# The four-expert relu sum of a chained convolution kernel: other row groups, the edge rows as hinges, and a new split over the engines

## The chip, the cores and the metric

One core of a Trainium2 chip runs the whole program. The metric is the time of one execution on the device, in microseconds, as the median of several runs. In the profile PE is TensorE's matmul, PEld its weight load, DVE is VectorE, ACT is ScalarE, POOL is GpSimd, SP issues DMAs.

## What is computed

The input x is 4 images of 32 channels, 64 x 64 pixels, float32. Four layers follow each other, each as x + f(norm(x)), where norm takes mean and variance over the pixels of one channel of one image. Layer 0 is a convolution with per-pixel weights, layer 1 a convolution with bilinear taps, layer 2 four experts, layer 3 two 3x3 convolutions. The change lies in the end of layer 2:

```python
for e in range(E):                       # four experts
    g = _gate(x, gk1[e], gk2[e])         # keeps 16 blocks of 4 x 4 pixels, zero elsewhere
    y = _conv(g, w1[e], stride=1, pad=1) + b1[e][None, :, None, None]
    y = jax.nn.relu(_bn(y, gamma1[e], beta1[e]))
    y = _conv(y, w2[e], stride=1, pad=1) + b2[e][None, :, None, None]
    y = _bn(y, gamma2[e], beta2[e])
    y = jax.nn.relu(y + x)
    out = out + y
return out
```

The gate is a softmax over a single channel, so all its values are equal and the 16 blocks kept are the first 16, the top four rows of the image. So an expert's second convolution differs from pixel to pixel only in the first rows and along the image's border; inside, it is one constant per expert and channel. The sum over the experts of relu(y + x) is then: inside the image, four relus of x plus a constant; in the top rows, the bottom row and the two edge columns, four relus of x plus a value per pixel or per column.

## The kernel before

The program holds x as the tile X, 128 partitions (4 images x 32 channels) x 4096 pixels, and works through the layers in one straight program per engine. Each engine has its own instruction list, in the order in which it stands in the code; engines wait for each other on counted semaphores. Nothing is reordered by a scheduler. A matmul, relu or addition waits until the semaphores that are named ahead of it have reached their counts, and everything behind it on its engine waits with it.

The stretch that the change touches runs so:

- TensorE finishes the second masked convolution (line 1049) into the banks ps0 to ps3, one bank per expert, eight rows of pixels each (seven differing ones, and one that stands for the bottom row). VectorE takes statistics of the banks (lines 1353 to 1362), ScalarE moves the banks into the tile Z (line 836). TensorE issues fillers (line 971), matmuls whose result nobody reads, two records each.
- TensorE averages the statistics over the images (lines 1056 to 1061). VectorE copies the averages (QO line 1369, QS line 1375), GpSimd takes powers (lines 706, 709), VectorE forms ZE, the constant of each expert and channel (line 1380).
- The inside of the image goes in eight groups of rows, `RELU_ROWS`. For each group TensorE copies the normalized image U (part of the tile UB) once for each image b into a bank of its own, with the 32 channels of that image repeated for the four experts (`copy_experts`, line 1079). A copy uses a quarter of TensorE's rows, so four copies fill it. VectorE turns copy b = 0 into relu(copy + ZE) in the tile RE (`relu_share`, line 1389), ScalarE the copies 1 to 3 (line 844). TensorE sums RE over the experts (line 1092) into bank ps2 or ps3, and VectorE adds that to X (line 1422). The copies go round six banks, so the copy numbered n waits for the relu of copy n - 6. RE has two buffers: the relus of group i wait for the sums of group i - 2.
- The edge rows: VectorE forms Z x scale + U for each expert (`edge_rows`, lines 1398 and 1399, in two pieces), ScalarE its relu (line 848), GpSimd adds the four and adds them to X (lines 732 to 739). The edge columns are GpSimd's alone (lines 719 to 730).
- VectorE takes statistics of the eight strips of X (`stats3`, line 1393), the aggregate MV (line 1149), GpSimd the power (line 529), VectorE and ScalarE write the normalized image IMG (lines 1432 and 851), and TensorE starts the first convolution of layer 3 (line 1108). Between the last addition and that convolution TensorE issues nine fillers, seven behind the last addition and two behind the coefficients:

```python
            pe.wait_ge(x3_rows_done, N_RELU)
            fill(7)
            pe.wait_ge(coef_ready, 2)
            fill(2)
```

These four lines are the same in both kernels.

Of the kernel before, what the change touches and what calls it, by code (L numbers as in the profile page):

```python
# [96 lines left out]
def build(nc, x, w0, pw, cw, w1, w2a, w2b, w3a, w3b, par, out):  # L97
    ctx = ExitStack()
    with ctx:
# [100 lines left out]
        ZC = sb("ZC", [P, NE, 2])[0]  # L200
# [4 lines left out]
        EC = sb("EC", [P, NE, H - 7, 2])[0]  # L205
# [89 lines left out]
        edge_rows_step = sem("edge_rows_step")  # L295
        edge_rows_relu = sem("edge_rows_relu")
# [198 lines left out]
        def _(gp):  # L495
# [202 lines left out]
            for i, s in enumerate((SROW, SROW2)):  # L698
# [12 lines left out]
            step(gp.tensor_tensor(Q2[:, 5, :], RSQ[:, 1:1 + NE], PAR[:, G2:G2 + NE], ALU.mult))  # L711
            gp.wait_ge(mean_ready, 1)
            step(gp.tensor_tensor(Q2[:, 6, :], N4[:, 2, :], Q2[:, 5, :], ALU.mult))
            gp.tensor_tensor(Q2[:, 6, :], Q2[:, 6, :], PAR[:, BE2:BE2 + NE], ALU.add).then_inc(bn2_ready, 1)
            gp.wait_ge(norm2_done, 1)
            edge = lambda m: m[:, 6 * W:(H - 1) * W].rearrange("p (r c) -> p r c", c=W)[:, :, 0:W:W - 1]

            sides = Z[:, :, 6 * W:7 * W:W - 1]
            step(gp.tensor_tensor(ZC[:, :, :], sides, Q2[:, 5, :].rearrange("p (e a) -> p e a", a=1).broadcast_to([P, NE, 2]), ALU.mult))
            step(gp.tensor_tensor(ZC[:, :, :], ZC[:, :, :], Q2[:, 6, :].rearrange("p (e a) -> p e a", a=1).broadcast_to([P, NE, 2]), ALU.add))  # L720
            gp.tensor_tensor(EC[:, :, :, :], edge(U).rearrange("p (a r) c -> p a r c", a=1).broadcast_to([P, NE, H - 7, 2]),
                             ZC[:, :, :].rearrange("p e (a c) -> p e a c", a=1).broadcast_to([P, NE, H - 7, 2]), ALU.add).then_inc(edge_cols_step, 1)
# [8 lines left out]
            gp.wait_ge(edge_rows_relu, 2)  # L731
            gp.tensor_tensor(T2[2][:, 0:7 * W], T2[2][:, 0:7 * W], T2[3][:, 0:7 * W], ALU.add).then_inc(edge_sum_step, 1)
            gp.wait_ge(edge_rows_relu, 4)
            gp.tensor_tensor(T2[0][:, 0:7 * W], T2[0][:, 0:7 * W], T2[1][:, 0:7 * W], ALU.add).then_inc(edge_sum_step, 1)
# [3 lines left out]
            gp.tensor_tensor(X[:, 0:6 * W], X[:, 0:6 * W], T2[0][:, 0:6 * W], ALU.add).then_inc(edge_rows_added, 1)  # L738
            gp.tensor_tensor(X[:, (H - 1) * W:PIX], X[:, (H - 1) * W:PIX], T2[0][:, 6 * W:7 * W], ALU.add).then_inc(edge_rows_added, 1)
# [7 lines left out]
        def _(act):  # L747
# [69 lines left out]
            act.activation(U[:, :], X[:, :], ACT.Identity, bias=NMR[:, 0:1], scale=RS[:, 0:1]).then_inc(norm2_done, 1)  # L817
            act.wait_ge(w3_summed, 1)
# [14 lines left out]
            for e in range(NE):  # L833
                if e == 2:
                    act.wait_ge(two_counted, 1)
                act.activation(Z[:, e, :], ps[e][:, :], ACT.Copy).then_inc(raw_z_copied, 1)
            act.wait_ge(z_by_expert, 1)
            for i in range(N_RELU):
# [6 lines left out]
                if 1 <= i < 1 + NE:  # L845
                    e = Z_ORDER[i - 1]
                    act.wait_ge(edge_rows_step, i)
                    act.activation(T2[e][:, 0:7 * W], T2[e][:, 0:7 * W], ACT.Relu, bias=Q2[:, 6, e:e + 1]).then_inc(edge_rows_relu, 1)
# [26 lines left out]
        def _(pe):  # L875
# [177 lines left out]
            fill(6)  # L1053
            pe.wait_ge(bn_input_ready, 2)
            for e in range(NE):
                pe.matmul(ps[4][32 * e:32 * e + 32, 0:2], AVG[:, 0, :], D2[:, :, e], start=True, stop=False)
            for e in range(NE):
                ins = pe.matmul(ps[4][32 * e:32 * e + 32, 1:2], AVG[:, 0, :], M2[:, e, 1:2], start=False, stop=True)
            ins.then_inc(averaged, 1)
            pe.matmul(ps[5][:, 0:2 * NE], AVG[:, :, :], D2[:, :, :].rearrange("p i e -> p (i e)"), start=True, stop=False)  # L1060
            pe.matmul(ps[5][:, NE:2 * NE], AVG[:, :, :], M2[:, :, 1], start=False, stop=True).then_inc(averaged, 1)
            fill(1, 6)
            pe.wait_ge(norm2_done, 1)
            pe.wait_ge(raw_z_copied, NE)
            fill(1, 6)
            pe.wait_ge(averages_copied, 2)

            def copy_experts(i):

                a, m = relu_px(i)  # L1070
                for b in range(B):
                    uses = [n for n in range(4 * i + b) if COPY_BANKS[n] == COPY_BANKS[4 * i + b]]
# [3 lines left out]
                    elif use >= 0:  # L1076
                        pe.wait_ge(relu_by_scalar, use // B * (B - 1) + use % B)
# [424 lines left out]
```

## Time and profile before

| | |
|---|---|
| median of 3 runs | 361.35 us (361.18 to 361.45) |
| profiled execution, its own time | 362.36 us |
| its span, first to last instruction | 360.2 us |
| TensorE busy, granted clock | 95% of the span, 0.997 |
| VectorE, ScalarE, GpSimd busy | 68%, 27%, 37% |
| end of the second masked convolution | 284.5 us |
| start of the first convolution of layer 3 | 313.69 us |

All times within the program are counted from the start of the span. The stretch of the change is 284.5 to 313.7, 29 us of the 360. A row of a timeline merges instructions of one line that follow each other without a gap: its first number is the start of the first, its second the time until the end of the last, xN how many. A matmul of float32 stands as two records in the timeline, one for each of its two passes. In the chain of waits a row is a piece of the path that ended last: its start, its length, and what held the path.

### The profile page before, as it was taken

How to read it: one execution, taken by the hardware profiler on the slowest of the kernel's cores; microseconds unless marked ns; L12 is line 12 of the kernel's file. 1: busy time of each engine (PE TensorE's matmuls, PEld its weight loads, DVE VectorE, ACT ScalarE, POOL GpSimd, SP SyncE). 2: the span in 40 equal slices, each digit the busy share in tenths (PEclk: the TensorE clock that was granted, in tenths of full speed). 3: DMA queues.
4: the chain of work that ended last, by engine and by line, in shares of the span. 5: the costliest groups of instructions: out<-in, count | busy, mean ns of one | idle time of the engine just before them, and what ended most of it. 6: DMA issues, size and time to landing. Idle time of an engine off the chain costs nothing.

```text
span 360.2 us, 13105 instructions
## 1 busy us (share of the span) xinstructions
PE 343.7 (95%) x5868; PEld 278.8 (77%) x5868; DVE 244.6 (68%) x374; ACT 96.0 (27%) x213; POOL 131.6 (37%) x280
## 2 busy tenths in 40 slices
PE   4999999999999999999999999899999999799994
PEld 3567899999999999999999999533376632455672
DVE  4684878888879789888888798734334379802262
ACT  1462002504225025034231050100051269332200
POOL 3538766849888250060141000318020075000001
PEclk9999999999999999999999999999999999999998
DMA  7913000000201203003013733342000000031023
GB/s 239 227 41 97 6 3 2 5 2 24 68 4 31 61 2 77 16 15 77 2 41 92 160 67 83 74 103 61 2 2 2 2 4 0 0 87 42 4 90 149
DMA packets 11688, 18.55 MB, mean 51 GB/s; under 512 B 3760, under 2 KB 4272, under 8 KB 11504
## 3 DMA queue, kind: packets, MB, share of 16 engines
q1 hardware_dynamic: 11056, 16.66, 18.5%
q8 instruction: 46, 0.75, 0.9%
q10 hardware_dynamic: 576, 1.05, 0.8%
q14 instruction: 10, 0.08, 0.1%
HBM read 6.13 MB, written 2.10 MB: 23 GB/s over the span
## 4 chain that ended last, share of the span: by engine, by line
PE 87%; DVE 6%; DMA 2%; issue 1%; POOL 1%; ACT 1%; POOLq 0%; SPq 0%; DVEq 0%; ACTq 0%
PE ps L899 55%; PE ps L1008 8%; PE ps L1108 6%; PE ps L1133 5%; PE ps L1049 3%; PE ps L1079 2%; DMA X<-in_x 2%; PE ps L953 2%; PE ps L1092 1%; PE ps L1039 1%; PE ps L971 1%; DVE UB L1162 1%; DVE ST L1393 1%; PE ps L965 1%; POOL RS L529 0%
## 5 line engine op out<-in xcount | busy, mean ns | idle before, releaser
L899 PE MATMUL ps<-WHI,HI 32*128 32x512 f32 x1152 | 147.5, 385 | 0.5 <-DVE PQ L1166 0.5
L899 PE MATMUL ps<-WHI,LO 32*128 32x512 f32 x1152 | 147.5, 385 | 0.0
L899 PE MATMUL ps<-WLO,HI 32*128 32x512 f32 x1152 | 146.7, 384 | 0.0
L899 PEld LDWEIGHTS ps<-WHI,HI 32*128 32x128 f32 x1152 | 131.3, 183 | 1.2 <-DVE PQ L1166 0.6
L899 PEld LDWEIGHTS ps<-WHI,LO 32*128 32x128 f32 x1152 | 130.8, 183 | 1.5 <-issue 1.0
L899 PEld LDWEIGHTS ps<-WLO,HI 32*128 32x128 f32 x1152 | 131.0, 183 | 0.8
L1196 DVE TENSOR_TENSOR PROD<-ps,PT 128x512 f32<-128x512 f32 x128 | 85.1, 683 | 27.6 <-PE ps L899 27.6
L1204 DVE TENSOR_REDUCE RED<-PROD 128x64 f32<-128x1024 f32 x64 | 78.1, 1220 | 2.2
L548 POOL TENSOR_TENSOR LO<-UB,HI 128x630 fp32r<-128x630 f32 (+1 forms) x24 | 34.8, 1476 | 62.8 <-ACT HI L757 54.7
L793 ACT ACTIVATE SUMS<-TURN 32x128 f32<-32x128 f32 x112 | 34.5, 308 | 52.9 <-DVE TURN L1212 51.7
L757 ACT ACTIVATE HI<-UB 128x630 fp32r<-128x630 f32 (+1 forms) x24 | 15.8, 723 | 92.4 <-PE ps L899 83.9
L1008 PE MATMUL ps<-SK,W 128*32 128x512 f32 x256 | 27.7, 592 | 0.3 <-ACT W L813 0.3
L1008 PEld LDWEIGHTS ps<-SK,W 128*32 128x32 f32 x256 | 9.8, 110 | 16.9 <-issue 16.9
L971 PE MATMUL ps<-REPL,ONE 128*128 128x256 f32 x86 | 20.9, 388 | 1.4 <-DVE X L1422 1.4
L1108 PE MATMUL ps<-IMG,W 32*32 32x512 f32 x576 | 19.9, 597 | 0.5 <-DVE IMG L1432 0.5
L971 PEld LDWEIGHTS ps<-REPL,ONE 128*128 128x128 f32 x86 | 15.6, 191 | 5.8 <-issue 2.1
L536 POOL TENSOR_TENSOR X<-X,SUMS 128x512 f32<-128x512 f32 x7 | 9.1, 1300 | 29.5 <-ACT SUMS L793 29.5
L1133 PE MATMUL ps<-HQ,W 32*32 32x512 f32 x576 | 19.7, 596 | 0.0
L1108 PEld LDWEIGHTS ps<-IMG,W 32*32 32x32 f32 x576 | 11.5, 103 | 8.3 <-issue 5.2
L743 POOL TENSOR_TENSOR OT<-T,X 128x512 f32<-128x512 f32 x1 | 1.3, 1271 | 43.9 <-ACT T L871 43.9
L1133 PEld LDWEIGHTS ps<-HQ,W 32*32 32x32 f32 x576 | 12.8, 103 | 5.4 <-issue 0.8
L1271 DVE SCALAR_TENSOR_TENSOR X<-ps,CON,X 128x512 f32<-128x512 f32 x8 | 6.0, 752 | 13.5 <-PE ps L1008 12.5
(261 smaller groups left out, 314.9 us busy)
## 6 DMA issues: line engine op xcount, KB each, us to landing
SK<-X SPq DMA_DIRECT2D x104, 64.0 KB, 2.0
RA<-in_w SPq DMA_DIRECT2D x12, 192.0 KB, 5.5
out_x<-OT SPq DMA_DIRECT2D x8, 256.0 KB, 2.1
SK<-X SPq DMA_DIRECT2D x4, 384.0 KB, 6.2
YQ<-IMG SPq DMA_DIRECT2D x16, 66.0 KB, 2.4
X<-in_x ACTq DMA_DIRECT2D x4, 256.0 KB, 5.7
X<-in_x SPq DMA_DIRECT2D x4, 256.0 KB, 5.4
W2A<-in_w2a SPq DMA_DIRECT2D x4, 144.0 KB, 2.5
```

The lines of the kernel that those rows point to most:

```text
L536: gp.tensor_tensor(xs, xs, SUMS[k % 2][:, :], ALU.add).then_inc(x1_done, 1)
L548: gp.tensor_tensor(strip_copy(LO, s, dx), strip_rows(s, dx), strip_copy(HI, s, dx).bitcast(F32), ALU.subtract).then_inc(lo_done, 1)
L757: act.activation(strip_copy(HI, s, dx), strip_rows(s, dx), ACT.Copy).then_inc(hi_done, 1)
L793: ins = act.activation(to, TURN[k % 2][32 * i:32 * i + 32, :, b, :].rearrange("p (h r) c -> p h r c", h=2), ACT.Copy)
L899: ins = pe.matmul(product_bank(n), strip_pixels(m, b, g, tap), wt[32 * b:32 * b + 32, tap, :], start=(i == 0), stop=(i == PROD_TAPS - 1))
L971: pe.matmul(ps[bank][:, 0:2 * P], ONE[:, :], REPL[:, :, :].rearrange("p (a b) c -> p a (b c)", a=1).broadcast_to([P, 2, P]), start=True, s ...
L1008: ins = pe.matmul(ps[k % 4][32 * b:32 * b + 32, :], W4[:, b, y, :], SK[:, b, a:a + CH], start=(y == 0), stop=(y == 3))
L1049: ins = pe.matmul(ps[e][32 * b:32 * b + 32, :], W2B[p, t, :], rows(HP[p, b, :], t % 3, CROWS, t // 3), start=(t == 0), stop=(t == TAPS - 1))
L1108: ins = pe.matmul(ps[4 * h + b][32 * q:32 * q + 32, :], W3[p, 0, t, :], rows(IMG[p, :], QR * q + CR * h + t % 3, CR, t // 3), start=(t == ...
L1133: ins = pe.matmul(ps[4 * n + q][32 * b:32 * b + 32, :], W3[p, 1, t, :], rows(HQ[p, b, :], CR * h + t % 3, CR, t // 3), start=(n == 0 and t ...
L1196: ve.tensor_tensor(by_expert(PROD[b // 2][:, b % 2 * CH:(b % 2 + 1) * CH]), by_expert(product_bank(n)), para.broadcast_to([P, C, E0]), ALU ...
L1204: ve.tensor_reduce(RED[:, g % RING, 64 * h:64 * h + 64], by_expert(PROD[h][:, :]), AX.X, ALU.add).then_inc(sum_done, 1)
```

## The change

- `RELU_ROWS` is now seven groups of eight rows each, rows 7 to 62; before it was six of eight rows, one of seven and one of two. Row 6 and the rows above it, and row 63, are the edge rows.
- ScalarE does all relus of the copies except three: numbers 0, 3 and 24 are VectorE's (`BY_VECTOR`).
- The edge rows: UB has a row ahead of the image in which ScalarE now writes the normalized bottom row, and ScalarE moves each bank into Z in two pieces, bottom row first. So one VectorE operation on 512 elements (`shift_edge_rows`) does an expert. The relu is written as a hinge, max(a, n) with n = minus the offset, with the offset added up at the end. Experts 0 and 1 are added to X by VectorE in one operation a piece (`hinge_edge_rows`: max, then add), experts 2 and 3 by GpSimd in the tile `half`. ScalarE's relus of the edge rows are gone.
- TensorE's copies of groups 0 and 1 stand ahead of the point where ZE is ready, one to three at a time, with fillers between them. The averages go to the banks ps7 and ps1.
- The statistics of X are nine: seven groups, the 7 edge rows, the bottom row.

Core of the diff (in after, line numbers are 12 to 48 higher from ScalarE's part on):

```diff
-RELU_ROWS = ((8, 16), (16, 24), (24, 32), (32, 40), (40, 48), (48, 56), (56, H - 1), (6, 8))
+RELU_ROWS = tuple((7 + CR * i, 7 + CR * (i + 1)) for i in range(7))
 N_RELU = len(RELU_ROWS)
-Z_ORDER = (2, 3, 0, 1)
-COPY_BANKS = (4, 5, 6, 7, 0, 1) * 6
+BY_VECTOR = (0, 3, 24)
+COPY_BANKS = (4, 5, 6, 0, 7, 1) * 5
...
+            half = OT[0]
+            gp.wait_ge(edge_rows_shifted, 1)
+            gp.tensor_scalar(half[:, :], T2[2][:, :], NZ[:, 2, 2:3], NZS[:, 0:1], ALU.max, ALU.subtract).then_inc(edge_sum_step, 1)
+            gp.wait_ge(edge_rows_shifted, 2)
+            gp.tensor_scalar(T2[3][:, :], T2[3][:, :], NZ[:, 3, 2:3], None, ALU.max).then_inc(edge_sum_step, 1)
             gp.wait_ge(edge_sum_step, 2)
-            gp.tensor_tensor(T2[0][:, 0:7 * W], T2[0][:, 0:7 * W], T2[2][:, 0:7 * W], ALU.add).then_inc(edge_sum_step, 1)
+            gp.tensor_tensor(half[:, :], half[:, :], T2[3][:, :], ALU.add).then_inc(edge_sum_step, 1)
             gp.wait_ge(edge_sum_step, 3)
...
             act.activation(U[:, :], X[:, :], ACT.Identity, bias=NMR[:, 0:1], scale=RS[:, 0:1]).then_inc(norm2_done, 1)
+            act.activation(UB[:, 0:W], X[:, PIX - W:PIX], ACT.Identity, bias=NMR[:, 0:1], scale=RS[:, 0:1]).then_inc(norm2_done, 1)
...
-                act.activation(Z[:, e, :], ps[e][:, :], ACT.Copy).then_inc(raw_z_copied, 1)
+                act.activation(Z[:, e, W:CH], ps[e][:, 0:7 * W], ACT.Copy).then_inc(raw_z_copied, 1)
+                act.activation(Z[:, e, 0:W], ps[e][:, 7 * W:CH], ACT.Copy).then_inc(raw_z_copied, 1)
...
-                for b in range(1, B):
+                for b in range(B):
+                    if B * i + b in BY_VECTOR:
+                        continue
...
-            fill(6)
+            pe.wait_ge(norm2_done, 2)
+            copy_experts(0, 0, 3)
+            fill(2)
+            pe.wait_ge(raw_z_copied, 2)
+            copy_experts(0, 3, 4)
+            fill(1)
+            pe.wait_ge(raw_z_copied, 4)
             pe.wait_ge(bn_input_ready, 2)
...
+            pe.wait_ge(raw_z_copied, 2 * NE)
+            fill(1, 2)
+            pe.wait_ge(averages_copied, 1)
+            copy_experts(1, 0, 1)
+            fill(1, 2)
             pe.wait_ge(averages_copied, 2)
...
+            copy_experts(1, 1, 2)
+            fill(2, 2)
+            copy_experts(1, 2, 4)
+            fill(1, 2)
...
+            def shift_edge_rows(e):
+
+                ve.scalar_tensor_tensor(T2[e][:, :], Z[:, e, :], Q2[:, 5, e:e + 1], UB[:, 0:CH], ALU.mult, ALU.add).then_inc(edge_rows_shifted, 1)
...
+                for at, part in ((slice(0, 7 * W), slice(W, CH)), (slice((H - 1) * W, PIX), slice(0, W))):
+                    ve.scalar_tensor_tensor(X[:, at], T2[e][:, part], NZ[:, e, 2:3], X[:, at], ALU.max, ALU.add).then_inc(edge_rows_half, 1)
```

TensorE between the second masked convolution and the first sum. Before, L971 is a filler, L1056 to L1061 the averages, L1079 a copy, L1092 a sum:

```order
L1049 MATMUL ps<-HP,W2B 32x512 x143
L971 MATMUL ps<-REPL,ONE 128x256 x6
L1056 MATMUL ps<-D_128,AVG 32x2 [waits bn_input_ready]
L1056 MATMUL ps<-D_128,AVG 32x2 x3
L1058 MATMUL ps<-M_139,AVG 32x1 x4
L1060 MATMUL ps<-D_128,AVG 128x8
L1061 MATMUL ps<-M_139,AVG 128x4
L971 MATMUL ps<-REPL,ONE 128x256
L971 MATMUL ps<-REPL,ONE 128x256 [waits raw_z_copied,norm2_done]
L1079 MATMUL ps<-UB,REPL 128x512 [waits averages_copied]
L1079 MATMUL ps<-UB,REPL 128x512 x5
L1079 MATMUL ps<-UB,REPL 128x512 [waits relu_by_vector]
```

The two copies that wait for a relu close the second group; the first sum follows them.

TensorE in the changed kernel, from the masked convolution to the averages (L983 is a filler, L1081 a copy, L1092 the first of the averages):

```order
L1061 MATMUL ps<-HP,W2B 32x512 x143
L1081 MATMUL ps<-UB,REPL 128x512 [waits norm2_done]
L1081 MATMUL ps<-UB,REPL 128x512 x2
L983 MATMUL ps<-REPL,ONE 128x256 x2
L1081 MATMUL ps<-UB,REPL 128x512 [waits raw_z_copied]
L983 MATMUL ps<-REPL,ONE 128x256
L1092 MATMUL ps<-D_128,AVG 32x2 [waits bn_input_ready,raw_z_copied]
```

The four copies of group 0 and three fillers stand where six fillers stood.

TensorE in the changed kernel, from the end of the averages to the first sum (L1097 ends the averages, L1119 is a sum):

```order
L1097 MATMUL ps<-M_140,AVG 128x4
L983 MATMUL ps<-REPL,ONE 128x256 [waits raw_z_copied]
L1081 MATMUL ps<-UB,REPL 128x512 [waits averages_copied]
L983 MATMUL ps<-REPL,ONE 128x256
L1081 MATMUL ps<-UB,REPL 128x512 [waits averages_copied]
L983 MATMUL ps<-REPL,ONE 128x256 x2
L1081 MATMUL ps<-UB,REPL 128x512 [waits relu_by_vector]
L1081 MATMUL ps<-UB,REPL 128x512 [waits relu_by_scalar]
L983 MATMUL ps<-REPL,ONE 128x256
L1119 MATMUL ps<-RE_116,REPL 32x512 [waits relu_by_scalar,relu_by_vector]
```

The four copies of group 1 stand between five fillers; before, they followed the copies of group 0 without anything between.

VectorE at the end of the stage, before (L1422 is an addition to X, L1389 a relu, L1393 a statistic, L1149 the aggregate):

```order
L1422 TENSOR_TENSOR X<-ps,X 128x8x62 [waits experts_summed]
L1389 TENSOR_SCALAR RE_117<-ps,ZE 128x128 [waits experts_summed,experts_copied]
L1393 BN_STATS ST<-X 128x6 [waits x3_rows_done]
L1422 TENSOR_TENSOR X<-ps,X 128x7x62 [waits experts_summed]
L1393 BN_STATS ST<-X 128x6 [waits x3_rows_done]
L1422 TENSOR_TENSOR X<-ps,X 128x2x62 [waits experts_summed]
L1393 BN_STATS ST<-X 128x6 [waits x3_rows_done]
L1393 BN_STATS ST<-X 128x6 [waits edge_rows_added]
L1393 BN_STATS ST<-X 128x6 [waits x3_rows_done]
L1149 BN_AGGR MV<-ST 128x2 [waits vector_step]
```

Three statistics stand between the last addition and the aggregate. The same place in the changed kernel (L1433 is an addition, L1416 a relu, L1439, L1473 and L1474 statistics, L1176 the aggregate):

```order
L1416 TENSOR_SCALAR RE_116<-ps,ZE 128x512 [waits experts_summed,experts_copied]
L1433 TENSOR_TENSOR X<-ps,X 128x8x62 [waits experts_summed]
L1439 BN_STATS ST<-X 128x6 [waits x3_rows_done] x2
L1473 BN_STATS ST<-X 128x6 [waits edge_rows_added]
L1474 BN_STATS ST<-X 128x6
L1433 TENSOR_TENSOR X<-ps,X 128x8x62 [waits experts_summed]
L1439 BN_STATS ST<-X 128x6 [waits x3_rows_done]
L1176 BN_AGGR MV<-ST 128x2 [waits vector_step]
```

Four statistics stand between the last two additions, one behind the last.

## Rows read from the trace of the kernel before

**Rows 1.** The page, busy time of each engine.
```profile
PE 343.7 (95%) x5868; PEld 278.8 (77%) x5868; DVE 244.6 (68%) x374; ACT 96.0 (27%) x213; POOL 131.6 (37%) x280
```

**Rows 2.** Chain of waits, 250 to 362 us: start, length, what held it.
```profile
284.56 0.57 DVE S L1353
...
287.64 0.24 PE ps L1056 x8
...
291.42 1.38 PE ps L1079 x4
292.80 0.12 issue
292.92 1.06 PE ps L1092 x8
...
308.82 1.80 DVE ST L1393 x3
...
310.64 0.38 DVE MV L1149
...
313.69 19.90 PE ps L1108 x538
```

**Rows 3.** Timeline of TensorE: start, length, line, operation, names, shapes, records.
```profile
284.46 2.86 PE L971 MATMUL ps<-REPL,ONE 128*128 128x256 f32 x12
...
288.34 1.11 PE L971 MATMUL ps<-REPL,ONE 128*128 128x256 f32 x4
289.38 3.41 PE L1079 MATMUL ps<-UB,REPL 32*128 32x512 f32 x16
...
293.92 1.14 PE L1079 MATMUL ps<-UB,REPL 32*128 32x512 f32 x8
294.99 1.06 PE L1092 MATMUL ps<-RE,REPL 128*32 128x512 f32 x8
...
308.88 4.36 PE L971 MATMUL ps<-REPL,ONE 128*128 128x256 f32 x18 [1.39 <-DVE X L1422]
```

**Rows 4.** Timeline of ScalarE, moves out of the banks and relus.
```profile
285.76 2.08 ACT L836 ACTIVATE Z<-ps 128x512 f32<-128x512 f32 x4
290.94 3.58 ACT L844 ACTIVATE RE<-ps,ZE 128x512 f32<-128x512 f32 x6 [3.10 <-PE ps L1079]
```

**Rows 5.** Timeline of VectorE.
```profile
289.33 0.21 DVE L1380 SCALAR_TENSOR_TENSOR ZE<-RSQ,QD,OWN 128x1 f32<-128x1 f32 x1
...
294.05 0.68 DVE L1422 TENSOR_TENSOR X<-ps,X 128x496 f32<-128x496 f32 x1 [0.87 <-PE ps L1092]
295.08 0.75 DVE L1389 TENSOR_SCALAR RE<-ps,ZE 128x512 f32<-128x512 f32 x1 [0.36 <-PE ps L1079]
295.74 0.61 DVE L1398 SCALAR_TENSOR_TENSOR T<-Z,Q,UB 128x384 f32<-128x384 f32 x1
...
298.13 1.30 DVE L1398 SCALAR_TENSOR_TENSOR T<-Z,Q,UB 128x384 f32<-128x384 f32 x1
299.36 0.27 DVE L1399 SCALAR_TENSOR_TENSOR T<-Z,Q,UB 128x64 f32<-128x64 f32 x1
...
306.01 0.66 DVE L1422 TENSOR_TENSOR X<-ps,X 128x496 f32<-128x496 f32 x1
306.58 0.34 DVE L1389 TENSOR_SCALAR RE<-ps,ZE 128x128 f32<-128x128 f32 x1
...
308.74 1.87 DVE L1393 BATCH_NORM_STATS2 ST<-X 128x6 f32<-128x512 f32 x3
```

**Rows 6.** Timeline of GpSimd.
```profile
290.60 0.20 POOL L711 TENSOR_TENSOR Q<-RSQ,PAR 128x4 f32<-128x4 f32 x1
...
294.41 1.38 POOL L724 TENSOR_SCALAR EC<-EC 128x456 f32<-128x456 f32 x1
...
297.43 0.51 POOL L730 TENSOR_TENSOR X<-X,EC 128x114 f32<-128x114 f32 x1
297.88 1.14 POOL L732 TENSOR_TENSOR T<-T,T 128x448 f32<-128x448 f32 x1
...
306.10 0.33 POOL L739 TENSOR_TENSOR X<-X,T 128x64 f32<-128x64 f32 x1
```

More of the change, by code:

```diff
@@ L715, in _ @@
[L715 to L722, printed above, removed]
+            by_column = lambda m: m.rearrange("p (e a) -> p e a", a=1).broadcast_to([P, NE, 2])
@@ new lines, in _ @@
+            edge = lambda m: m[:, 7 * W:(H - 1) * W].rearrange("p (r c) -> p r c", c=W)[:, :, 0:W:W - 1]
+            gp.wait_ge(norm2_done, 2)
+            gp.tensor_tensor(EC[:, :, :, :], edge(U).rearrange("p (a r) c -> p a r c", a=1).broadcast_to([P, NE, H - 8, 2]),
+                             NZ[:, :, 0:2].rearrange("p e (a c) -> p e a c", a=1).broadcast_to([P, NE, H - 8, 2]), ALU.subtract).then_inc(edge_cols_step, 1)
+            step(gp.tensor_tensor(NZS[:, :], NZ[:, 0:2, 2], NZ[:, 2:4, 2], ALU.add))
@@ L723, in _ @@
+            gp.tensor_tensor(NZS[:, 0:1], NZS[:, 0:1], NZS[:, 1:2], ALU.add).then_inc(offsets_ready, 1)
+            gp.wait_ge(offsets_ready, 2)
             gp.wait_ge(edge_cols_step, 1)
@@ L1051, in _, with relu_done, copy_experts @@
             ins.then_inc(masked_conv2_done, 1)
-            fill(6)
+            def relu_done(use):
+                earlier = sum(use > v for v in BY_VECTOR)
+                if use in BY_VECTOR:
+                    pe.wait_ge(relu_by_vector, earlier + 1)
+                else:
+                    pe.wait_ge(relu_by_scalar, use + 1 - earlier)
+            def copy_experts(i, b0=0, b1=B):
+                a, m = relu_px(i)
+                for b in range(b0, b1):
+                    n = B * i + b
+                    if n >= 6:
+                        relu_done(n - 6)
+                    p = slice(32 * b, 32 * b + 32)
+                    pe.matmul(copy_bank(i, b)[:, 0:m], REPL[p, :, :], U[p, a:a + m], start=True, stop=True).then_inc(experts_copied, 1)
@@ L1062, in _ @@
[L1062 to L1065, printed above, removed]
-            pe.wait_ge(averages_copied, 2)
[L1068 to L1072, printed above, removed]
-                    use = uses[-1] if uses else -1
-                    if use >= 0 and use % B == 0:
-                        pe.wait_ge(relu_by_vector, use // B + 1)
-                    elif use >= 0:
-                        pe.wait_ge(relu_by_scalar, use // B * (B - 1) + use % B)
-                    p = slice(32 * b, 32 * b + 32)
-                    pe.matmul(copy_bank(i, b)[:, 0:m], REPL[p, :, :], U[p, a:a + m], start=True, stop=True).then_inc(experts_copied, 1)
@@ L1083, in _ @@
+            fill(2, 2)
+            copy_experts(1, 2, 4)
+            fill(1, 2)
             for i in range(N_RELU):
-                if i + 1 < N_RELU:
+                if 1 <= i < N_RELU - 1:
                     copy_experts(i + 1)
                 _, m = relu_px(i)
-                pe.wait_ge(relu_by_vector, i + 1)
-                pe.wait_ge(relu_by_scalar, (B - 1) * (i + 1))
+                mine = sum(v < B * i + B for v in BY_VECTOR)
+                pe.wait_ge(relu_by_vector, mine)
+                pe.wait_ge(relu_by_scalar, B * i + B - mine)
@@ new lines, in _ @@
+            for e in (2, 3):
+                shift_edge_rows(e)
+            add_rows(0)
+            for e in (0, 1):
+                shift_edge_rows(e)
+            ve.wait_ge(offsets_ready, 1)
+            hinge_edge_rows(0)
+            add_rows(1)
+            hinge_edge_rows(1)
+            add_rows(2)
+            ve.wait_ge(edge_cols_added, 1)
+            stats3(0)
+            stats3(1)
+            add_rows(3)
+            stats3(2)
+            add_rows(4)
+            stats3(3)
+            relu_share(24)
```

111 lines of the change are left out of this document (53 added, 58 removed).

## The prediction

> **What bounds the kernel now.** I read the page first: TensorE is busy 95% of the span [rows 1], but that is a share over stages, and the change touches one stage only, from the end of the masked convolutions to the start of the first convolution of the last layer. So I read next the chain of waits over that stretch [rows 2], then the timeline of each engine in it [rows 3 to 6]. The reader is to see three pieces. From 284.56 to 287.64 VectorE's statistics hold the chain; TensorE runs six fillers in that time [rows 3] and does nothing useful. From 287.64 to 292.92 come the averages, the expert norms, the first copies and their relus. From 292.92 to 308.82 copies and sums follow each other on TensorE with a period of 293.92 to 294.99 plus 1.00, about 2.07 us for a full group [rows 3], now and then stretched by ScalarE. Then VectorE works off a tail of three statistics, 308.82 to 310.62 [rows 2], and TensorE, after nine fillers, starts the next convolution at 313.69 [rows 2, 3]. From there to the end TensorE is the path, and the change leaves that part alone. So what the change is worth is how far the 313.69 moves.
>
> **Prices.** Four copies beside each other hold TensorE from 293.92 to 294.99, 1.07 us; four sums 1.00 us (issued at 292.92, the next copies at 293.92) [rows 2, 3]. A filler costs 0.44 us: six last 2.86, two last 1.11, so four more cost 1.75 [rows 3]. Two fillers take from 288.34 to 289.38 until copies can start, 1.04 us, so k fillers cost 0.43k + 0.18, the 0.18 for changing between the whole array and a quarter of it. The operation that the trace does not show is a lone copy between fillers. Its lower bound is a fourth of a group, 0.27 us, if it ran beside the fillers; the upper one is a whole group, 1.07 us. The nearest row decides: in the chain two copies, which had to wait for their banks, last 1.38 us [rows 2], no less than four. A copy is two passes, one behind the other, and four copies use four quarters side by side. I take 1.07 for one, two, three or four.
>
> **First part: TensorE before the first sum.** Now it is one row of work from 284.46, where the fillers started before [rows 3]: three copies 1.07, two fillers 1.04, a lone copy 1.07 (its bank is free by then: ScalarE starts the moves out of the banks at 285.76 and does four in 2.08 [rows 4]; each is now cut into two pieces, which I put at 0.1 us more, hidden), one filler 0.61. Sum 3.79, so 288.25. The averages were waited for until 287.64 [rows 2]; now their input is there and TensorE is late: +0.61. The averages take 0.70 (287.64 to the filler at 288.34), to 288.95. Then a filler 0.61, a copy 1.07, a filler 0.61, a copy 1.07, two fillers 1.04, two copies 1.07, a filler 0.61: 6.08, so the first sum can be issued at 295.03. Its other inputs are early: the offset ZE was there at 289.54 [rows 5], now at 290.15, and a relu takes 0.75 [rows 5], so the four relus of group 0 are done by about 292. Before, the first sum came at 292.92 [rows 2]: +2.11. The five copy steps and six filler groups are 9.87 us, with the averages 10.57; the old order had both groups of copies, side by side, and its fillers in the 8.46 us from 284.46 to 292.92.
>
> **Second part: seven groups with ScalarE's relus.** ScalarE does six relus in 3.58 us [rows 4], one of 0.69 and five steps of 0.57. It now has all four of a group, 2.28 us, where TensorE needs 2.07. A second loop is a little longer over two groups: last relu to sum 0.13 (292.80 to 292.92 [rows 2]), sum 1.00, copies to the next relu 1.16 (293.92 to 295.08 [rows 3, 5]), relus 3 x 0.57 + 0.69 = 2.40, together 4.69 for two groups. By hand: the copies of group 2 start at 296.03, its relus at 297.19; group 3 at 299.47; group 4 at max(301.75, 299.59 + 2.29) = 301.88; group 5 at 304.16; group 6 at 304.28 + 2.29 = 306.57, with three relus on ScalarE, the last done at 308.40 (VectorE's one, 306.57 to 307.31, is earlier). The sum of group 5 is issued at 304.16 + 2.40 + 0.13 = 306.69, that of group 6 at 308.53.
>
> **Third part: VectorE's tail.** A sum reaches VectorE's addition 1.13 us after its issue (292.92 to 294.05 [rows 2, 5]). Addition 5 starts at 307.82. Behind it the order puts four statistics ahead of addition 6: steps of 0.57 (306.01 to 306.58 [rows 5]) after the addition, 0.60 after each full statistic (three in 1.87 [rows 5]), 0.53 after the one of 448 (between 0.57 for 384 [rows 2] and 0.68), some 0.20 after the one of 64. So addition 6 starts at 310.32, not at the 309.66 at which its sum is there, and ends at 310.98. One statistic follows, to 311.71, and the aggregation starts at 311.74, where it started at 310.64 [rows 2]: +1.10.
>
> **Fourth part: the fillers behind it.** They wait for the last addition, start 0.06 us later (308.82 to 308.88 [rows 2, 3]) and are nine: 9 x 0.43 + 0.18 = 4.05. Before, three statistics ran after the last addition and the image was the later of the two. Now one runs, the image would allow the convolution at 311.74 + 3.05 = 314.79, and the fillers hold TensorE until 310.98 + 0.06 + 4.05 = 315.09. The next convolution starts at 315.1 in place of 313.69: **+1.4 us**.
>
> **What costs nothing.** VectorE's four two-piece edge products become four whole ones and four hinge pieces; from addition 0 (296.16) to addition 5 (307.82) it has 11.66 us for five additions 3.30, two products 1.50, hinges 1.92, four statistics 2.72 and a relu 0.74, 10.18 in all (0.75 and 0.68 are estimates from 0.61 for 384 and 0.27 for 64 [rows 5]). The cover is 1.5 us. GpSimd's chain ran from 290.60 to 297.94 [rows 6]; 0.6 later and with two small operations more it ends by about 299. Two hinges, which no row shows, lie between 1.14 (an addition of 448) and 1.38 scaled to 512, 1.55 [rows 6]; I take 1.55 each, then additions of 1.30, 1.14 and 0.33: 304.9, against a need at 309.6. Its cover is 4.7 us. The extra row of the normalized image is 0.2 us on an idle ScalarE.
>
> The profiled execution took 362.36 us, 2.16 around its span of 360.2; the runs have their median at 361.35, 1.0 lower. I add the 1.4 to the median: 362.75, given as **362.7**.
>
> **Rivals.**
> *Faster.* Lone copies run beside the fillers and cost near their lower bound. Then the first sum waits for the second relu of VectorE, about 291.9, and ScalarE sets the pace from 290.2: 22 steps of 0.57 and 0.12 end group 5 at 302.9, addition 5 at 304.2, addition 6 ends at 307.3, the fillers at 311.5: 2.2 us less, 359.2. It needs a first sum before 293.6, since 295.03 less 1.4 is break-even. For it speaks only that four copies share the array; against it the two copies in 1.38 us.
> *No change.* The changes of array shape cost less, because weights are loaded ahead. Without the 0.18 and the 0.21 of all eleven steps the first sum is 2.1 us earlier, and half of that leaves +0.35: 361.7.
> *Shared port, slower still.* In before a product of 384 took 0.61, and 1.30 when it started at 298.13 inside GpSimd's addition of 297.88 to 299.02 [rows 5, 6]: 0.69 lost. Six two-input operations of VectorE now lie between 296 and 301, beside GpSimd's column and hinge work: up to 6 x 0.69 = 4.1, of which 1.5 are covered, so addition 5 and all behind it move by up to 2.6: 365.3. It decides only from 1.5 us of blocking on. The Trainium skill (SBUF — State Buffer, "Who interferes with whom") says that a VectorE instruction with two SBUF inputs and a GpSimd instruction that reads SBUF exclude each other for a whole instruction; the 1.30 agrees with it. By that rule GpSimd can be the one that waits, too, which its 4.7 us cover.
>
> **How the numbers follow.** Forecast 0.58 (361.9 to 363.5 with ScalarE's step at 0.55 or 0.60 and the shape changes a third cheaper), no change 0.20, faster 0.14, shared port 0.08. A measurement of this kernel tells 0.2%, 0.7 us, from no change: faster below 360.6, slower above 362.1. A little of the forecast's case lies inside: faster 0.14, same 0.24, slower 0.62. The range of 360.8 to 363.6 leaves out most of the faster rival and of the port.
>
> **What the changed profile would show.** Right: averages at about 288.2, the first sum at 295 with TensorE busy without a gap before it, ScalarE's relus at 0.57 steps with gaps at groups 1 and 2, addition 6 right behind the statistic of 64, nine fillers without a gap and the convolution directly behind them near 315. Wrong: a first sum before 293.6; a gap between fillers and convolution; products or hinges of VectorE over 1.2 us more than twice.

## The result and the profile after

The changed kernel took **367.34 us** (median of 5 runs, 367.07 to 369.07), the kernel before, run beside it, 361.39 (361.18 to 362.14): 1.0163 times as long, interval 1.0144 to 1.0183, **5.95 us slower**. The prediction of 362.7 with a range to 363.6 had the sign and missed the size. The profiled execution is the 369.07, the longest of the five. Single runs of most kernels, of the one before too, are 1 to 2 us longer at a mean granted clock of 0.990 to 0.994, so small differences are read from the runs at 0.995 or more, where the kernel before takes 361.0 to 361.8 in nearly all.

The page of the changed kernel, busy time of TensorE (it answers to [rows 1]) and its granted clock over 40 slices of 9.2 us, in tenths:

```profile
PE 351.0 (96%) x5852; PEld 280.8 (77%) x5852; DVE 243.0 (66%) x369; ACT 96.3 (26%) x215; POOL 133.7 (36%) x282
...
PEclk9999999999999999999999999999999759999998
```

TensorE is busier than before with fewer instructions, and the clock row has a 7 and a 5 in it. The same stretch in windows: length, busy time and count for each engine, then the granted clock, DMA share, GB/s:

```profile
284.00:288.00 4.00, 4.00 (x24) 1.57 (x14) 2.99 (x11) 2.69 (x12) 0.00 (x0) 1.00 0.00 0
288.00:292.00 4.00, 4.00 (x28) 1.76 (x26) 3.12 (x13) 1.88 (x4) 2.19 (x6) 0.72 0.01 2
292.00:296.00 4.00, 4.00 (x8) 1.67 (x6) 1.13 (x2) 0.77 (x2) 3.67 (x6) 0.50 0.01 4
296.00:300.00 4.00, 4.00 (x12) 1.21 (x14) 0.00 (x0) 1.26 (x2) 3.76 (x5) 0.50 0.00 0
300.00:304.00 4.00, 4.00 (x24) 0.68 (x16) 2.39 (x3) 0.37 (x1) 3.11 (x3) 0.57 0.00 0
304.00:308.00 4.00, 3.92 (x32) 1.19 (x24) 3.30 (x8) 4.00 (x8) 1.28 (x2) 1.00 0.00 0
```

From about 289.8 to 303.4 TensorE ran at 0.50, the 1.2 GHz level, and it was busy for all 4.00 us of each window. So TensorE, as the profile counts it, was not idle when the clock fell. What TensorE did is in its timeline (copies are line 1081, fillers 983, sums 1119; it answers to [rows 3]):

```profile
284.38 1.13 PE L1081 MATMUL ps<-UB,REPL 32*128 32x512 f32 x6
...
288.19 0.24 PE L1092 MATMUL ps<-D,AVG 128*32 128x2 f32 x8
...
288.89 0.68 PE L983 MATMUL ps<-REPL,ONE 128*128 128x256 f32 x2
289.50 1.86 PE L1081 MATMUL ps<-UB,REPL 32*128 32x512 f32 x2
291.29 1.22 PE L983 MATMUL ps<-REPL,ONE 128*128 128x256 f32 x2
292.44 2.07 PE L1081 MATMUL ps<-UB,REPL 32*128 32x512 f32 x2
294.44 2.08 PE L983 MATMUL ps<-REPL,ONE 128*128 128x256 f32 x4
296.45 2.08 PE L1081 MATMUL ps<-UB,REPL 32*128 32x512 f32 x4
298.46 1.22 PE L983 MATMUL ps<-REPL,ONE 128*128 128x256 f32 x2
299.61 1.94 PE L1119 MATMUL ps<-RE,REPL 128*32 128x512 f32 x8
301.48 2.07 PE L1081 MATMUL ps<-UB,REPL 32*128 32x512 f32 x8
303.48 1.06 PE L1119 MATMUL ps<-RE,REPL 128*32 128x512 f32 x8
...
317.47 4.15 PE L983 MATMUL ps<-REPL,ONE 128*128 128x256 f32 x18 [1.32 <-DVE X L1433]
321.56 1.92 PE L1135 MATMUL ps<-IMG,W 32*32 32x512 f32 x49
```

The averages start at 288.19, as forecast (288.25). Then a lone copy holds TensorE for 2.00 (292.44 to 294.44) in place of the 1.07 of the sum, two fillers for 2.01 (294.44 to 296.45) in place of 1.04, and the first sum comes at 299.61 and not at 295.03. The clock rose again after the first sums of full height and four copies side by side. From the sum at 303.48 on everything runs at its old pace. The convolution starts at 321.56, 7.87 behind the 313.69 of [rows 2].

### The profile page after: what moved, and what is told of

Its sections match the earlier page's. It is cut to its first block, busy times and chain, and to the rows that moved or that the text cites. A ratio compares the mean times of both kernels' runs of the same rounds, so it can differ in the third digit from the quotient of the medians.

```text
span 367.1 us, 13071 instructions
## 1 busy us (share of the span) xinstructions
PE 351.0 (96%) x5852; PEld 280.8 (77%) x5852; DVE 243.0 (66%) x369; ACT 96.3 (26%) x215; POOL 133.7 (36%) x282
## 3 DMA queue, kind: packets, MB, share of 16 engines
q10 hardware_dynamic: 576, 1.05, 0.8%
## 4 chain that ended last, share of the span: by engine, by line
PE 90%; DVE 4%; DMA 2%; issue 1%; POOL 1%; ACT 1%; POOLq 0%; SPq 0%; DVEq 0%; ACTq 0%
PE ps L911 54%; PE ps L1020 8%; PE ps L1135 5%; PE ps L1160 5%; PE ps L1081 4%; PE ps L983 4%; PE ps L1061 3%; PE ps L1119 2%; DMA X<-in_x 2%; PE ps L965 2%; PE ps L1051 1%; DVE UB L1189 1%; PE ps L977 1%; DVE S L1359 0%; DVE ST L1185 0%
## 5 line engine op out<-in xcount | busy, mean ns | idle before, releaser
L983 PE MATMUL ps<-REPL,ONE 128*128 128x256 f32 x86 | 23.8, 417 | 1.3 <-DVE X L1433 1.3
L983 PEld LDWEIGHTS ps<-REPL,ONE 128*128 128x128 f32 x86 | 16.3, 202 | 11.2 <-issue 7.3
L1135 PE MATMUL ps<-IMG,W 32*32 32x512 f32 x576 | 18.9, 596 | 0.0
L860 ACT ACTIVATE RE<-ps,ZE 128x512 f32<-128x512 f32 x25 | 15.2, 691 | 11.8 <-PE ps L1081 9.6
L1135 PEld LDWEIGHTS ps<-IMG,W 32*32 32x32 f32 x576 | 12.7, 103 | 5.6 <-issue 1.2
```

What stands on the lines that cost most here:

```text
L983: pe.matmul(ps[bank][:, 0:2 * P], ONE[:, :], REPL[:, :, :].rearrange("p (a b) c -> p a (b c)", a=1).broadcast_to([P, 2, P]), start=True, s ...
L1135: ins = pe.matmul(ps[4 * h + b][32 * q:32 * q + 32, :], W3[p, 0, t, :], rows(IMG[p, :], QR * q + CR * h + t % 3, CR, t // 3), start=(t == ...
```

## Experiments: the clock

Theory **quarter**: a copy that stands alone fills 32 of TensorE's 128 rows, and during such copies the granted clock falls. Rivals: it is the going back and forth between tile shapes, or the loss has nothing to do with the clock and is ScalarE's pace. The first three kernels ran on one chip, and so did "group 1 four at a time" of the next section. A run without a profile is said to have the fall by its time and its mean clock: 367 us or more, at most 0.986.

**Full-height copies.** The three copies that stand alone use weights with zeros in the other 96 rows, on the whole of U; the order stays.

```diff
+                    if 3 <= n <= 5:
+                        pe.matmul(copy_bank(i, b)[:, 0:m], TALL[:, b, :], U[:, a:a + m], start=True, stop=True).then_inc(experts_copied, 1)
+                        continue
```

> The three copies that TensorE issues alone (numbers 3, 4, 5) use weights with zeros in the other 96 rows, so each takes the whole height of the array; all else is the changed kernel, and the result is the same. Theory 'quarter': copies issued alone leave three quarters of the array's rows unused, and after several of them the granted clock fell from 2.4 to 1.2 GHz at 289.75. Then it stays at 1.00 here until the end of the stage, the first sum comes near 295.0 (in the changed kernel 299.6) and the time is what the prediction's sum gave, 362 to 363.5. Rival 'thin stretch': the clock fell for something else in that stretch (the averages of one and two columns, the many changes of shape), whatever height the copies have. Then it falls at about 290 here too and the time is 366 to 368.

Ten runs, 361.75 to 363.96, none with a mean clock under 0.990: not one has the long fall. The windows of its profile (columns as above):

```profile
288.00:292.00 4.00, 4.00 (x17) 2.58 (x16) 3.61 (x14) 2.35 (x4) 2.67 (x6) 1.00 0.02 6
292.00:296.00 4.00, 4.00 (x27) 1.22 (x30) 1.80 (x3) 1.41 (x4) 3.66 (x6) 1.00 0.00 0
```

Two of the full-height copies with the filler between them, in its TensorE timeline:

```profile
288.92 1.02 PE L1086 MATMUL ps<-UB,TALL 128*128 128x512 f32 x2
289.77 0.59 PE L988 MATMUL ps<-REPL,ONE 128*128 128x256 f32 x2
290.21 1.02 PE L1086 MATMUL ps<-UB,TALL 128*128 128x512 f32 x2
```

In the stretch the clock stays at 1.00, 2.4 GHz, and the first sum comes at 293.71, earlier than the 295.0 expected. The profiled run, one of the longer ones with 363.39 us, lost its clock later and for a short time (0.71 from 308 to 312), where TensorE had waited 1.32 us for VectorE: the nine last fillers took 5.77 and not 4.15. Against the changed kernel only the height of three matmuls differs, and with it the change of shape: a copy and its filler take 290.21 - 288.92 = 1.29 here. **Quarter fillers** below parts the two.

**The old order in the changed kernel.** TensorE's six fillers, averages, two fillers, then groups 0 and 1 four at a time; all else as changed.

```diff
+            fill(6, 6)
...
+            fill(2, 2)
+            pe.wait_ge(averages_copied, 2)
+            copy_experts(0)
+            copy_experts(1)
```

> The changed kernel with TensorE's old order alone: six fillers, the averages, two fillers, then the copies of groups 0 and 1 four at a time. Theory 'quarter': no copy stands alone, the clock stays at 1.00, the first sum comes at 292.5 to 293, two microseconds earlier than the prediction's schedule, and the next convolution near 313.0: 360.3 to 361.3. Rival 'loop': the clock falls because ScalarE now paces the groups and leaves TensorE with gaps; then it falls here too, later in the stage, and the time is 364 or more.

Six runs, 360.19 to 363.35; at a clock of 0.997 or more 360.2 and 360.4, **some 1.0 below the kernel before** on this chip (361.4 at 0.995 or more). The seven groups with ScalarE's relus, the hinges and the tail are all in it, so the rival of ScalarE's pace falls, and the loss lies in TensorE's new order. Its sums come at 292.71, 294.77, 297.44, 299.75, 302.18, 304.49 and 306.37.

**The order alone in the kernel before.** Nothing but the early copies is taken over, with the banks and the wait of GpSimd that they need.

```diff
-            copy_experts(0)
+            copy_experts(0, 0, 3)
+            fill(2)
...
+            copy_experts(1, 0, 1)
+            fill(1, 2)
...
+            copy_experts(1, 2, 4)
+            fill(1, 2)
```

> The kernel before with the changed order of TensorE alone: copies of groups 0 and 1 one to three at a time among the same fillers, averages in the same banks as in the changed kernel; relus, edge rows, groups and statistics as before. Theory 'quarter': the clock falls near 290 and the first sum comes near 299.5; the time is 366 to 368, all of the loss. Rival 'loop': the clock stays, the first sum comes near 295 and the time is 362 to 363.5.

Ten runs: six at 363.0 to 363.3, one at 364.75, three at 367.8 to 368.4 with clocks of 0.981 to 0.986. By their times three runs have the fall, so the order brings it by itself, but in fewer runs than "quarter" expected. The profiled run had none, and its first sum came at 294.94. The six at 363.0 to 363.3 show what the order costs at full clock, some 1.7 us. On this chip, then, the order with lone copies of 32 rows had the fall in three runs of ten, and with copies of 128 rows in none of ten.

**The changed kernel again**, unaltered, on a second and a third chip.

> The changed kernel itself, unaltered, on the same chip as the three runs beside it, to see how constant its loss is. Theory "quarter" (copies that stand alone fill 32 of TensorE's 128 rows, and the granted clock falls to 0.5 during them): the fall comes in the stretch from the averages to the first sum, between about 289.5 and 303.5 of the span, in most runs, and the time is 366.5 to 369; a run without the fall would be some 6 us shorter, 361 to 362.5. Rival "loop" (ScalarE's pace decides): the same time in every run whatever the clock.

On the second, six of ten runs took 370.2 to 372.3 (clock 0.968 to 0.974), the other four 362.4 to 364.3. Two groups, as expected, both longer than expected. The profiled run, 364.33, had only a short fall at the last fillers (0.65 from 312 to 316).

> The changed kernel unaltered, beside the two others on the same chip. From its ten runs on the chip before, six with the fall at 370.2 to 372.3 and four without at 362.4 to 364.3: again two groups of runs, with nothing between 365 and 366.5, the lower one at 362.3 to 364.4. All in one group would say that the chip, and not the run, decides.

On the third, three of ten took 367.1 to 370.6, seven 362.5 to 364.4. So with the first five, 14 of 25 runs have the fall, and the result above, where all five had it, is the kernel with it; in the two later series 9 of 20 did. The profiled run on the third chip, 362.48 us, had none at all (TensorE's timeline):

```profile
284.28 1.13 PE L1081 MATMUL ps<-UB,REPL 32*128 32x512 f32 x6
...
288.08 0.24 PE L1092 MATMUL ps<-D,AVG 128*32 128x2 f32 x8
...
289.39 1.12 PE L1081 MATMUL ps<-UB,REPL 32*128 32x512 f32 x2
290.44 0.70 PE L983 MATMUL ps<-REPL,ONE 128*128 128x256 f32 x2
291.07 1.12 PE L1081 MATMUL ps<-UB,REPL 32*128 32x512 f32 x2
...
294.87 1.07 PE L1119 MATMUL ps<-RE,REPL 128*32 128x512 f32 x8
...
296.94 1.07 PE L1119 MATMUL ps<-RE,REPL 128*32 128x512 f32 x8
...
308.54 1.06 PE L1119 MATMUL ps<-RE,REPL 128*32 128x512 f32 x8 [0.82 <-issue]
310.93 4.15 PE L983 MATMUL ps<-REPL,ONE 128*128 128x256 f32 x18 [1.32 <-DVE X L1433]
315.01 3.41 PE L1135 MATMUL ps<-IMG,W 32*32 32x512 f32 x98
```

One program, with and without: the first sum 299.61 against 294.87 (4.74 later), its step to the second 3.87 against 2.07 (1.80), and from there to the convolution 18.08 against 18.07. The fall costs 4.74 + 1.80, and the convolutions stand 321.56 - 315.01 = 6.55 apart. That is the longest of the first five runs. The other four are 4.6 to 5.0 above 362.5, the second chip's six 7.7 to 9.8; no profile shows how long their clock was low.

**Quarter fillers.** The eight fillers among the early copies use 32 rows too, so no change of shape is left beside the copies.

```diff
-            fill(1, 2)
+            quarter_fill(1, 2)
...
+                for _ in range(n):
+                    pe.matmul(ps[bank][:, 0:2 * P], ONE[0:32, :], REPL[0:32, :, :].rearrange("p (a b) c -> p a (b c)", a=1).broadcast_to([32, 2, P]), start=True, stop=True)
```

> The changed kernel with the eight fillers that stand among the early copies issued on 32 of the 128 rows, as the copies are: no change of tile shape between a lone copy and a filler is left, and the rows in use are fewer still. The output is the reference's. Theory "quarter": the granted clock falls as in the changed kernel or earlier, a stretch of at least 10 us at 0.5 from 287 to 290 on, time 366.5 to 371. Rival "change of shape" (the clock falls because the array goes back and forth between a full and a quarter tile and stands in between): no fall, a lone copy with its filler some 0.1 to 0.2 us shorter than in the kernel before with the order alone, time 361 to 362.5.

Five runs, 367.09, three at 364.0 to 364.4 (0.983 to 0.985), one at 361.34 (0.990). Windows of the profiled run, which is the 367.09:

```profile
288.00:292.00 4.00, 3.86 (x30) 2.30 (x31) 3.17 (x18) 2.41 (x8) 1.56 (x2) 0.79 0.00 2
292.00:296.00 4.00, 4.00 (x18) 2.59 (x19) 2.07 (x4) 2.50 (x5) 3.39 (x9) 0.50 0.01 4
296.00:300.00 4.00, 4.00 (x20) 0.72 (x16) 2.22 (x4) 0.66 (x2) 3.72 (x5) 0.50 0.00 0
```

The clock falls with no change of shape beside the copies, so the fall does not need one; this rests on the one profiled run. From the averages to the first sum it took 5.87 (289.91 to 295.78), mostly at 0.50; with the full-height copies that took 5.31 (288.40 to 293.71) at 1.00. So the stretch does less work here, and the clock falls all the same: its length is not the cause either. Of the 367.09 some 3.2 belong to two short falls elsewhere: the masked convolution ended 1.5 late (285.86 against 284.38 in the changed kernel's profile), and the last nine fillers took 5.84 and not 4.15. Without them it would be some 363.9, about what the three runs at 364.0 to 364.4 took; whether these have the long fall is not shown, as they have no profile. The times were below the 366.5 that "quarter" expected. The early matmuls are cheaper here: the lone copy of group 0 and the filler behind it, on other rows, stand side by side in the trace (both from 287.88).

**Pairs** and **lone copies twice** change how much stands alone, on the chip of the third series. Group 1 goes as two pairs of 64 rows with two fillers ahead of each; or each of the three lone copies is issued twice.

```diff
-            fill(1, 2)
-            pe.wait_ge(averages_copied, 1)
-            copy_experts(1, 0, 1)
-            fill(1, 2)
+            fill(2, 2)
             pe.wait_ge(averages_copied, 2)
-            copy_experts(1, 1, 2)
+            copy_experts(1, 0, 2)
```

> The changed kernel with the four early copies of group 1 issued as two pairs side by side (64 of the 128 rows) with two fillers ahead of each, instead of two copies alone and one pair. One copy of group 0 still stands alone. Theory "quarter" (the granted clock falls because copies stand alone on 32 rows): fewer falls than in the changed kernel on the same chip, at most two runs in ten with a mean granted clock under 0.985; a run without the fall 361.3 to 361.8, as one copy of 1.07 us less stands before the first sum. Rival "any narrow tile" (what matters is that tiles of less than full height stand there at all): as many runs with the fall as the changed kernel has.

```diff
+                    if 3 <= n <= 5:
+                        pe.matmul(copy_bank(i, b)[:, 0:m], REPL[p, :, :], U[p, a:a + m], start=True, stop=True)
```

> The changed kernel with the three copies that stand alone (the last of group 0, the first two of group 1) issued twice each, the second writing the same numbers over the first: three more matmuls of 32 rows, 1.06 us each, in the stretch before the first sum. The output is the reference's. Theory "quarter": the fall comes in more runs than in the changed kernel on the same chip, in nearly all, with a mean clock of 0.965 to 0.980 and 372 to 378 us; a run without it would take 365.0 to 365.9 (3 x 1.06 more than 362.4). Rival "chance" (the chip takes the clock back now and then, whatever TensorE does there): the same share of runs as the changed kernel beside it, and most runs near 365.5.

Pairs: ten runs, 361.15 to 365.11, none under 0.986; three without any fall at 361.2 to 361.4. In four runs, 364.7 to 365.1, the clock was 0.986. The profiled one of them has 1.00 from 284 to 308 and two short falls elsewhere: its masked convolution ended 1.6 late (285.98), and behind the stretch, after TensorE's idle wait for VectorE, the clock was 0.62 from 312 to 316 and the last fillers took 5.84. The two make up 3.3 of its 3.4 us. The other three, alike in time and clock, have no profile; a clock of 0.986 came also in one run of the kernel before and one of the old order, which have no lone copies there. Twice: four runs of four at 373.4 to 375.3, clock 0.969 to 0.973. Its windows:

```profile
288.00:292.00 4.00, 4.00 (x27) 2.14 (x26) 2.32 (x12) 1.07 (x2) 1.62 (x3) 0.69 0.01 2
292.00:296.00 4.00, 4.00 (x7) 1.30 (x5) 1.93 (x3) 0.88 (x2) 3.43 (x9) 0.50 0.02 4
...
304.00:308.00 4.00, 4.00 (x22) 0.76 (x25) 1.25 (x3) 1.13 (x3) 0.00 (x0) 0.68 0.00 0
```

On this one chip 4 of 4 runs (twice) and 3 of 10 (as changed) have the fall, and with pairs none is seen, though three runs of ten may hide a shorter one. "Chance" would need four of four at a share of three in ten, which is unlikely; "any narrow tile" is not ruled out by the pairs. More weight have the 28 runs in which group 1 goes four at a time, six of the old order and 22 of the next section. All their copies are of 32 rows, and none took over 363.4 us, on the two chips where 9 of 20 runs with the changed kernel's lone copies had the fall. So the lone copies of group 1 bring the fall, and at full height or side by side they do not. What remains open is why one run of the same program has the fall and the next not; nothing in the program differs, and no run here tells.

## Experiments: the end of the stage

**Group 1 four at a time**, group 0 early as in the change.

```diff
-            fill(1, 2)
-            pe.wait_ge(averages_copied, 1)
-            copy_experts(1, 0, 1)
...
+            fill(4, 2)
+            pe.wait_ge(averages_copied, 2)
+            copy_experts(1)
```

> The changed kernel with group 0 as it is (three copies, two fillers, one copy, a filler) but after the averages four fillers and then group 1 four copies at a time. Theory 'quarter': one lone copy is not enough for the clock to fall; it stays at 1.00, the first sum comes at about 292.0 and the time is 359.5 to 361. If the clock falls here, the three copies side by side and one lone copy suffice already: 364 or more.

Five runs, 359.86 to 361.99; the two at a clock of 0.999 took 359.9, 1.5 below the kernel before on this chip. In its profile the clock is 1.00 from 284 to 316. The ratio to it is 0.9954 (0.9921 to 0.9987). Group 0 early, and group 1 side by side, keeps the gain of the change and loses the fall.

**Another order on VectorE**, on top of that: one statistic goes ahead of addition 5, one behind addition 6.

```diff
             relu_share(24)
+            stats3(4)
             add_rows(5)
-            stats3(4)
             stats3(5)
             ve.wait_ge(edge_rows_added, 2)
             ve.bn_stats(ST[:, 7, :], X[:, 0:7 * W])
-            ve.bn_stats(ST[:, 8, :], X[:, (H - 1) * W:PIX])
             add_rows(6)
+            ve.bn_stats(ST[:, 8, :], X[:, (H - 1) * W:PIX])
```

> The changed kernel with group 1 copied four at a time and with another order on VectorE near the end: the statistic of group 4 ahead of addition 5, and the statistic of the last edge row (64 columns) behind the last addition, so that one 0.61 and one 0.60 statistic stand between additions 5 and 6 and not four. It tests the prediction's third part (add 6 comes late because VectorE is busy with four statistics, and not because the last sum is late) against the rival that the last sum or GpSimd's edge rows hold it. Third part right: add 6 ends 0.5 to 0.6 us nearer to the last sum (its start 0.05 to 0.2 behind the sum's end and not 0.72), the fillers start that much earlier, the convolution too as long as the nine fillers stand before it; time 0.4 to 0.6 below the run with group 1 four at a time, undisturbed runs 359.3 to 359.5. Rival: add 6 stays where it was, time 359.8 to 359.9.

Ten runs, 359.24 to 361.42; five of them 359.24 to 359.55. The ratio to before is 0.9954 (0.9933 to 0.9975). VectorE's last rows:

```profile
305.12 0.66 DVE L1427 TENSOR_TENSOR X<-ps,X 128x496 f32<-128x496 f32 x1
305.81 0.69 DVE L1433 BATCH_NORM_STATS2 ST<-X 128x6 f32<-128x512 f32 x1
306.43 0.61 DVE L1467 BATCH_NORM_STATS2 ST<-X 128x6 f32<-128x448 f32 x1
306.95 0.66 DVE L1427 TENSOR_TENSOR X<-ps,X 128x496 f32<-128x496 f32 x1
```

TensorE's last sum and the convolution:

```profile
305.76 1.06 PE L1113 MATMUL ps<-RE,REPL 128*32 128x512 f32 x8 [0.71 <-issue]
...
311.75 6.63 PE L1129 MATMUL ps<-IMG,W 32*32 32x512 f32 x200
```

The last sum and addition 6 with group 1 four at a time and the old tail (TensorE, then VectorE):

```profile
307.33 1.07 PE L1113 MATMUL ps<-RE,REPL 128*32 128x512 f32 x8 [0.71 <-issue]
...
309.11 0.66 DVE L1427 TENSOR_TENSOR X<-ps,X 128x496 f32<-128x496 f32 x1
```

The last sum was issued at 305.76 and addition 6 started 1.19 later; with the old tail it was 309.11 - 307.33 = 1.78. That is 0.59 gained, and the runs are 0.3 to 0.6 shorter than the 359.9 (of another chip). So VectorE's four statistics did hold addition 6.

**Two fillers moved up**, on top of that.

```diff
+            fill(2)
             pe.wait_ge(x3_rows_done, N_RELU)
-            fill(7)
+            fill(5)
```

> The kernel with the other order near the end, and with two of the nine last fillers moved up behind the last sum, ahead of the wait for the last addition: seven stand behind it. It tests the prediction's fourth part (nine fillers hold the first convolution of layer 3, whose images lie ready before) against the rival that the images themselves are what it waits for. Fourth part right: the convolution starts when the first image strips are written, 0.3 to 0.5 us earlier against add 6 than with nine fillers; with the order alone before it, time 358.8 to 359.2 in undisturbed runs, 2 to 2.5 below the kernel before. Rival: no gain over the order alone, 359.3 to 359.5. TensorE's idle time before the fillers goes, so a short fall of the granted clock at the fillers, as one run of the full-height copies had it, is not expected here.

Seven runs, 358.92 to 360.95, those at 0.996 or more 358.9 to 359.3; ratio 0.9941 (0.9918 to 0.9965). It is some 2 us below the kernel before, the lowest ratio here. TensorE's timeline:

```profile
306.02 1.06 PE L1113 MATMUL ps<-RE,REPL 128*32 128x512 f32 x8 [0.71 <-issue]
307.02 4.24 PE L983 MATMUL ps<-REPL,ONE 128*128 128x256 f32 x18
311.72 6.82 PE L1130 MATMUL ps<-IMG,W 32*32 32x512 f32 x202 [0.46 <-DVE IMG L1475]
```

The convolution now waits 0.46 for the image, and starts 311.72 - 306.02 = 5.70 behind the last sum's issue, 5.99 (311.75 - 305.76) with nine fillers behind the addition: 0.29 gained. So the fillers did hold it. That rests on the traces: the medians with and without this edit, 360.17 and 360.03, don't tell the two kernels apart. Four of the seven runs have a mean clock of 0.990 to 0.992, so the lower clock of single runs did not go away with the idle time ahead of the fillers.

## Why the prediction was wrong, point by point

The failed step is **Prices**: "I take 1.07 for one, two, three or four", which puts the granted clock at 1.00 throughout, without a reason. Each row that it used was read at that clock and used for an order of work that the kernel before does not have: copies alone, with fillers, for 6 us (288.95 to 295.03 in the first part). At 0.50 the lone copy is 2.00, not 1.07, and the filler behind it 1.15 (291.29 to 292.44), not 0.61. None of the rivals had the clock, and the bounds of a lone copy, 0.27 and 1.07, held the upper one for a limit that it was not. The range could not reach 367.

The other steps stand, as the run without the fall shows; times are that run's, 0.18 early as its masked convolution ended at 284.28 and not at 284.46.
- **First part.** Averages 288.08 (forecast 288.25), first sum 294.87 (295.03); a lone copy 1.05 (289.39 to 290.44), the filler behind it 0.63. Right at full clock; 299.61 - 295.03 = 4.58 short with the fall.
- **Second part.** Steps from sum to sum 2.07, 2.67, 2.31, 2.42, 2.32, 1.88, forecast 2.07, 2.6, 2.3, 2.4, 2.3, 1.84. Right at full clock; the first was 3.87 with the fall.
- **Third part.** Addition 6 behind the statistic of 64, its end at 310.88 (forecast 310.98). The run with the fall has the same tail, later as a whole (VectorE's timeline, which answers to [rows 5]):

```profile
314.92 1.28 DVE L1439 BATCH_NORM_STATS2 ST<-X 128x6 f32<-128x512 f32 x2
316.11 0.61 DVE L1473 BATCH_NORM_STATS2 ST<-X 128x6 f32<-128x448 f32 x1
316.64 0.21 DVE L1474 BATCH_NORM_STATS2 ST<-X 128x6 f32<-128x64 f32 x1
316.76 0.66 DVE L1433 TENSOR_TENSOR X<-ps,X 128x496 f32<-128x496 f32 x1
```

- **Fourth part.** Nine fillers 4.08 (310.93 to 315.01), the convolution directly behind them at 315.01 (forecast 315.1). The 0.3 that the image would be earlier was there, by the 0.29 gained with two fillers moved up.
- **What costs nothing.** The covers held, with a term too small: GpSimd's first hinge, with two operations in one, took 2.08, and 2.48 in the run without the fall, not 1.55. There GpSimd ended at 305.7 and not at 304.9; 3.9 of the 4.7 were left. GpSimd's timeline in the profiled 369.07, which answers to [rows 6]:

```profile
298.23 2.08 POOL L743 TENSOR_SCALAR OT<-T,NZ,NZS 128x512 f32<-128x512 f32 x1
300.28 1.57 POOL L745 TENSOR_SCALAR T<-T,NZ 128x512 f32<-128x512 f32 x1
```

- **Rivals.** "Faster" needed lone copies near 0.27; they cost a whole group. "No change" needed the changes of shape to be nearly free; they cost 1.68 - 1.29 = 0.39 for going there and back, as forecast (0.18 + 0.21). "Shared port" showed, and lost no time at the end: without the fall two edge products took 1.89 instead of 1.40 beside GpSimd's column work, and GpSimd's hinge took 2.48 instead of 2.08 beside VectorE's hinges. In the run with the fall one product took 1.54 and the other 0.74. The prediction's 1.30 agrees with its rule only roughly: waiting until GpSimd's addition ended, 298.13 to 299.02, and then 0.61 of work would be 1.50.

Without the fall the sum comes out: 362.4 to 362.8 in the runs at 0.995 or more, about 1.2 above the kernel before at the same clock, where 1.4 was forecast. With it the times are 367.1 to 372.3. As nothing in the prediction decides between the two, a first series without the fall would have met its number by luck.

## What to carry to other kernels

An order that puts matmuls of a quarter of the rows by themselves on TensorE is priced at both clock levels, not at the duration that four side by side show: here 1.07 or 2.00 us each, and all that stands behind them too, until the clock is back. Issue narrow matmuls side by side, or give the lone one full height with zero weights, which cost no more time here (1.29 us with its filler, against 1.68). Run such a kernel more than once and on more than one chip before its time is believed: 14 of 25 runs were 5 to 10 us longer than the shortest.

## What was not expected of the hardware

- TensorE's granted clock went to 0.50 (1.2 GHz) for some 13.6 us (289.8 to 303.4) while its busy share was 4.00 of 4.00 us, after copies of 32 rows with full-height fillers between them. The Trainium skill (TensorE: Matmul & The Clock Gate, Part 1: The HAM clock gate) says that the clock has these two levels and follows how busy TensorE has been, and that the point at which it changes differs from run to run. The two levels agree with these traces; here not only the point but the fall itself differs from run to run (14 of 25). What differs is that the clock fell here with TensorE busy without a gap; with the three lone copies at 128 rows in place of 32 none of ten runs had the long fall.
- A GpSimd tensor_scalar of 128x512 with two operations took 2.08 us, with one 1.57: the second operation is not free there.
